# One expert weighting per round moved from ScalarE to VectorE, and one tanh moved behind the eighth gelu, in a gated-linear-attention and mixture-of-experts kernel

## What was changed

In the rounds of steps 3 to 13 the weighting at place e = 6 (the unit with number 4 of the round's eight) is made by VectorE, ahead of its own addition, and no longer by ScalarE between the table load and the exponentials. The tanh of the pair of units 2 and 3 stood at e = 6 ahead of the table load; it now stands at e = 7, behind the eighth gelu and the weighting there, in all rounds. ScalarE's next weighting waits for one more sum, since it writes `ya` in an order shared with VectorE.

```diff
+        def by_vector(step, e):
+            return e == 6 and step < FAR
...
             def weigh_first(u):
                 wait(act, down_done, u + 1)
-                wait(act, mix_done, u - 1)
+
+                wait(act, mix_done, u if u % UNITS == 5 else u - 1)
                 act.activation(ya[u % 2][:, :], y_ps[u % 2][:, 0:P], ACT.Copy,
                                scale=slot[u % RING][:, PA:PA + 1]).then_inc(ya_done, 1)
...
                     if units(k, e, 0) is not None:
                         gelu(units(k, e, 0))
-                    u = units(k, e, -3)
-                    if u is not None and (u % 2 == 1 or u == SLOTS - 1) and e == 6:
-                        silu_tanh(u // 2)
                     if e == 6 and k < FAR:
                         act.preload_act_table_set("natural_log_exp_and_others")
-                    if units(k, e, -2) is not None:
+                    if units(k, e, -2) is not None and not by_vector(k, e):
                         weigh_first(units(k, e, -2))
-                    u = units(k, e, -3)
-                    if u is not None and (u % 2 == 1 or u == SLOTS - 1) and e != 6:
-                        silu_tanh(u // 2)
+
+                    for u in (units(k, 6, -3) if e == 7 else None, units(k, e, -3) if e != 6 else None):
+                        if u is not None and (u % 2 == 1 or u == SLOTS - 1):
+                            silu_tanh(u // 2)
...
+            def weigh_own(u):
+                wait(dve, down_done, u + 1)
+                wait(dve, ya_done, u)
+                dve.tensor_scalar(ya[u % 2][:, :], y_ps[u % 2][:, 0:P], slot[u % RING][:, PA:PA + 1], None,
+                                  ALU.mult).then_inc(ya_done, 1)
...
                     if units(k, e, -2) is not None:
+                        if by_vector(k, e):
+                            weigh_own(units(k, e, -2))
                         add_second(units(k, e, -2))
```

## What the kernel has to compute

```python
xn = _layernorm(x, axis=-1)
s = gla(xn)                 # state = state * g + k v^T ; o = q state ; gate * norm(o) @ Wo

logits = tokens @ router_w.T
topk_vals, topk_idx = jax.lax.top_k(logits, TOP_K)
weights = jax.nn.softmax(topk_vals, axis=-1)
h = jax.nn.gelu(jnp.einsum('td,edf->etf', tokens, w1), approximate=False)
out_all = jnp.einsum('etf,efd->etd', h, w2)
ffn = jnp.sum(weights[:, :, None] * gathered, axis=1)

x = x + s * silu(ffn)
```

## The kernel as it stood

| | before |
|---|---|
| median of 3 runs | 470.4 us (470.2 to 472.08) |
| profiled execution: its time, its span | 470.11 us, 468.2 us |
| PE busy | 355.1 us (76%) |
| VectorE (DVE) busy | 344.5 us (74%) |
| GpSimd (POOL) busy | 307.8 us (66%) |
| ScalarE (ACT) busy | 275.5 us (59%) |
| mean granted TensorE clock | 0.948 |

### One profiled run, no edit

One profiled execution on the slowest core, in us unless ns is written; L12 is line 12 of the kernel. 1 busy time (PEld: TensorE's weight loads), 2 busy tenths in 40 slices (PEclk: granted clock), 3 DMA queues, 4 the chain that ended last, 5 costly groups with the idle time before them and its releaser, 6 DMA issues.

```text
span 468.2 us, 10949 instructions
## 1 busy us (share of the span) xinstructions
PE 355.1 (76%) x2909; PEld 270.7 (58%) x2909; DVE 344.5 (74%) x808; ACT 275.5 (59%) x608; POOL 307.8 (66%) x339
## 2 busy tenths in 40 slices
PE   0543255655679999999999999999999999885730
PEld 0422132222267778787878786978787878753320
DVE  7986878776767685868685868677777768585784
ACT  1583361455165859494858586766767675843361
POOL 5708787777542675848485757584857666777881
PEclk9999999669989999999999999999999999997975
DMA  5889111133220121211111121212121211012668
GB/s 139 251 243 126 52 37 52 58 111 114 76 63 19 32 58 35 53 37 48 47 45 45 45 53 35 54 36 55 35 56 31 59 35 37 18 36 76 249 167 238
DMA packets 49928, 35.79 MB, mean 76 GB/s; under 512 B 6680, under 2 KB 45344, under 8 KB 49872
## 3 DMA queue, kind: packets, MB, share of 16 engines
q1 hardware_dynamic: 44912, 24.83, 20.6%
q0 software_dynamic: 4960, 10.27, 7.2%
HBM read 16.93 MB, written 18.14 MB: 75 GB/s over the span
## 4 chain that ended last, share of the span: by engine, by line
PE 52%; POOL 7%; issue 6%; ACT 5%; DVE 1%; DMA 1%; POOLq 0%; SPq 0%; ACTq 0%; DVEq 0%
PE y_ps L1244 16%; PE state_ps L1171 9%; PE h_ps L1234 4%; PE h_ps L1236 4%; PE h_ps L1235 4%; ACT L621 3%; PE misc_ps L1270 2%; POOL kv L302 2%; PE misc_ps L1111 2%; PE misc_ps L1109 2%; PE misc_ps L1110 2%; PE turn_ps L1214 2%; PE misc_ps L1207 1%; ACT h_act L566 1%; PE misc_ps L1180 1%
## 5 line engine op out<-in xcount | busy, mean ns | idle before, releaser
L442 POOL DMA_INDIRECT mixed<-silu,slot x91 | 93.4, 1026 | 78.2 <-DVE silu L971 65.3
L1244 PE MATMUL y_ps<-w_sb,h_act 128*128 x728 | 100.3, 281 | 0.2
L1244 PEld LDWEIGHTS y_ps<-w_sb,h_act 128*128 128x128 f32 x728 | 88.6, 192 | 2.4 <-issue 1.1
L422 POOL DMA_INDIRECT slots<-row,place_u x64 | 66.2, 1035 | 30.8 <-issue 19.0
L961 DVE SCALAR_TENSOR_TENSOR mix<-y_ps,slot,ya 128x128 f32<-128x128 f32 x91 | 31.8, 349 | 62.2 <-ACT ya L571 62.1
L1234 PE MATMUL h_ps<-slot_t,w_hi 128*128 128x128 f16 x364 | 67.8, 220 | 9.3 <-ACT h_act L566 9.3
L566 ACT ACTIVATE h_act<-h_ps 128x512 f32<-128x512 f32 x91 | 54.6, 602 | 28.9 <-PE h_ps L1236 27.2
L1171 PE MATMUL state_ps<-kv,tri 128*128 128x512 f32 x120 | 65.5, 628 | 5.9 <-DVE qs L901 4.9
L506 ACT ACTIVATE proj<-misc_ps 128x448 f32<-128x448 f32 x64 | 34.7, 542 | 56.7 <-PE misc_ps L1111 56.7
L1235 PE MATMUL h_ps<-slot_t,w_hi 128*128 128x128 f16 x364 | 67.6, 220 | 0.0
L1236 PE MATMUL h_ps<-slot_t,w_lo 128*128 128x128 f16 x364 | 67.6, 219 | 0.0
(11 more groups left out here) (270 smaller groups left out, 797.4 us busy)
## 6 DMA issues: line engine op xcount, KB each, us to landing
slot<-slots SPq DMA_DIRECT2D x91, 65.5 KB, 1.9
xs<-in_L_attn_inputs_dram SPq DMA_DIRECT2D x32, 128.0 KB, 3.0
out_dram<-xs SPq DMA_DIRECT2D x32, 128.0 KB, 2.3
slots<-pad SPq DMA_DIRECT2D x55, 65.5 KB
back<-mixed SPq DMA_DIRECT2D x7, 256.0 KB, 3.8
mixed<-silu,slot POOLq DMA_INDIRECT x91, 2.3
w_raw<-in_L_ffn_w_dram SPq DMA_DIRECT2D x1, 1024.0 KB, 7.6
w_sb<-in_L_ffn_w_dram SPq DMA_DIRECT2D x2, 512.0 KB, 9.5
```

Source lines behind the costliest of these rows:

```text
L422: pool.indirect_dma_start(slots[:, :], bass.IndirectOffsetOnAxis(place_u[:, t:t + 1], 0), row[:, t, :], None).then_inc(sent[t // TILES], 16)
L442: pool.indirect_dma_start(mixed[:, :], bass.IndirectOffsetOnAxis(slot[u % RING][:, TOKEN:TOKEN + 1].bitcast(U32), 0), silu[u // 2 % SILU][ ...
L1244: m = pe.matmul(y_ps[u % 2][:, i * P:(i + 1) * P], h_act[u % 3][:, (2 * i + f) * P:(2 * i + f + 1) * P], w2_sb[f][:, bass.ds(experts[u][i] ...
```

## On the chip

The kernel now needs 1.1% less time.

| | before | after |
|---|---|---|
| median (lowest to highest) | 471.33 us (470.2 to 473.41, 6 runs) | 465.91 us (464.47 to 468.1, 6 runs) |
| ratio after / before | | 0.9888, 95% interval 0.9863 to 0.9912 |
| span of the profiled execution | 468.2 us | 465.4 us |
| one round of the loop | 24.39 us | 23.88 us |
| TensorE's wait for the eighth gelu, in all | 9.3 us | 3.2 us |

The ratio stands for 0.0112 x 471.33 = 5.3 us. The round is read from the starts of ScalarE's first table load in the steps; ten rounds lie between the two lines of each kernel.

A forecast was written before the change was run, and what follows sets the result against it. TensorE was taken to bound the kernel; 0.43 us (tanh) plus 0.27 us (weighting), 0.70 us over ten or eleven rounds, made 6.5 to 7.5 us; with about 1 us kept back, 470.4 - 6.2 = 464.2 us, range 462.3 to 468.2.

The forecast's parts named there:

- The place of the gain: TensorE's wait before the up-projection at e = 1 of the next round, for the eighth gelu: 11 waits, 9.3 us.
- The weighting at 0.27 us: Weighting taken out of ScalarE's exponential block and made by VectorE: 229.15 - 228.88 = 0.27 us a round.
- The tanh at 0.43 us: Tanh taken from ahead of ScalarE's table load: starts at 227.16, load at 227.59, so 0.43 us a round.
- the 1 us that the forecast kept back for other waits: About 1 us taken off the gain for rounds in which another wait takes over.
- Nothing behind it should come later: The tanh behind the eighth gelu delays the ninth gelu by 0.43 us, against its own start 0.70 us earlier.
- the prediction's first sentence: Between steps 3 and 14 TensorE runs almost without a break and bounds the kernel.
- The silu of the moved tanh's pair: VectorE's silu, for which GpSimd waits, was to end about half a microsecond earlier.
- The strongest way to the other side: GpSimd's outer products come late after the moved tanh; TensorE waits equally long at the state products: about 470.5 us.
- The gap of 0.81 us as a ceiling: TensorE's wait before the up-projection in the round shown, 0.81 us, within which the 0.70 us earlier eighth gelu falls.

The follow-up runs named there:

- The kernel with the shorter block: The changed kernel with the exponential e_pos and the one making the heads' 1/deviation left out, output not the reference's: 460.84 us, ratio 0.9769 to the kernel before.

## Looking back

### Why the prediction was right, and where its sum was too large

**Main cause.** The kernel became 5.3 us faster (ratio 0.9888, 0.9863 to 0.9912) since ScalarE's stretch from the start of the seventh gelu of a round to the start of the eighth got 0.56 us shorter (5.40 us before, 4.84 us after), and TensorE waits for that eighth gelu once a round, before the up-projection that writes its bank. This wait fell from 9.3 us in eleven rounds to 3.2 us, by 0.55 us a round, and the round from 24.39 to 23.88 us. It is shown by runs in three ways: with the weighting alone on VectorE the round was 24.13 us, with the tanh alone moved it was 24.13 us too (each about 0.26 us shorter, together 0.51 us, as against 0.50 us in the full change); with the weighting on VectorE but an activation of its size left in its place, and the tanh ahead of the load, the round was 24.42 us and the kernel no faster than before (ratio 1.0005).

**The time forecast: right, 1.7 us too low.** Forecast were 464.2 us, with a range of 462.3 to 468.2 us, and 465.91 us were measured. Of the difference, 0.9 us is the kernel before, which came at 471.33 us in six runs where the forecast started from 470.4 us of three; the rest is the gain, forecast at 6.2 us, measured at 5.4 us between the medians and 5.3 us by the ratio.

**The place of the gain: right.** The prediction took the wait for the eighth gelu as the one gap to win from, with ScalarE's block between the two gelus as its cause.

**The weighting at 0.27 us: right.** It was priced from its start to the start of the next activation. The distance of the two table loads fell from 3.19 to 2.93 us, by 0.26 us.

**The tanh at 0.43 us: the term that was too large.** It was also priced from start to start, but what follows it is a table load. In the kernel before, the tanh begins 0.49 us after the gelu begins, while the gelu (0.60 us) is still ending; the load begins only when the activation ahead of it has ended: at 227.59 us behind a tanh that ends at 227.57 us, and, with the tanh gone, at 227.64 us behind a gelu that ends at 227.63 us. From the seventh gelu's start to the load it is 0.92 us with the tanh and 0.61 us without it. The tanh was worth 0.31 us, and 0.43 us + 0.27 us = 0.70 us should have been 0.57 us. With 0.57 us, and the 1 us that the forecast kept back for other waits, the sum would have been 11 x 0.57 - 1 = 5.3 us in place of 6.2 us. That it meets the measured 5.3 us to the tenth is partly luck: the interval is 4.1 to 6.5 us wide, and the loss elsewhere that the trace shows is nearer 0.6 us than 1 us (below). The Trainium skill's page "ScalarE: Activation LUTs", section "What ACT_TABLE_LOAD costs", says that back-to-back activations overlap by about 93 ns; this trace agrees (0.60 us long, 0.49 us from start to start, 0.11 us). The same section puts a switch of tables at 1283 ns for the load and about 1380 ns for a drain. The load agrees (1.28 us), the drain does not show here: e_neg begins 228.93 - 227.64 = 1.29 us after the load begins, and the load begins when the activation before it ends. The measurement decides: a switch costs the load and the lost overlap at its two ends.

**"Nothing behind it should come later": not quite, it cost 0.05 us a round.** The prediction let the moved tanh delay the ninth gelu by 0.43 us against a start that is 0.70 us earlier. But TensorE's up-projection behind the eighth gelu is earlier too, and what counts is the distance to it. The usual round before and after, the up-projection, then VectorE's next sum and its `qs` (states times queries, which reads the bank that TensorE needs), then the state product of TensorE that waits for `qs`:

```profile
184.14 0.23 PE L1234 MATMUL h_ps<-slot_t,w_hi 128*128 128x128 f16 x1 [0.81 <-ACT h_act L566]
...
185.42 0.35 DVE L961 SCALAR_TENSOR_TENSOR mix<-y_ps,slot,ya 128x128 f32<-128x128 f32 x1
...
189.29 0.68 DVE L901 TENSOR_TENSOR qs<-state_ps,q_dec 128x512 f32<-128x512 f32 x1
...
190.12 0.67 PE L1171 MATMUL state_ps<-kv,tri 128*128 128x512 f32 x1
```

```profile
184.96 0.23 PE L1244 MATMUL h_ps<-slot_t,w_hi 128*128 128x128 f16 x1 [0.25 <-ACT h_act L569]
...
186.55 0.35 DVE L969 SCALAR_TENSOR_TENSOR mix<-y_ps,slot,ya 128x128 f32<-128x128 f32 x1 [0.21 <-ACT ya L575]
...
190.16 0.67 DVE L903 TENSOR_TENSOR qs<-state_ps,q_dec 128x512 f32<-128x512 f32 x1
...
190.98 0.67 PE L1181 MATMUL state_ps<-kv,tri 128*128 128x512 f32 x1 [0.18 <-DVE qs L903]
```

Counted from the up-projection, the sum comes at 1.59 us instead of 1.28 us, as ScalarE's weighting behind the tanh is late; VectorE makes up most of it, but `qs` comes at 5.20 us instead of 5.15 us and the state product at 6.02 us instead of 5.98 us. The product stands at 6.01 to 6.03 us in the usual rounds of all three kernels with the tanh moved, and at 5.97 to 5.98 us in the kernel before and in the two that leave the tanh where it was. So 0.56 us less from gelu to gelu makes a round shorter by 0.50 us. That the tanh's new place causes it follows from this comparison; a run that keeps the gain and moves the tanh elsewhere was not made.

This also limits the prediction's first sentence, that TensorE runs almost without a break and bounds the kernel. The state product starts 0.15 us after `qs` has ended, in the kernel before and in every other that ran, in all of ten rounds looked at in each. That this distance never changes says that TensorE waits for VectorE there once a round, although the view of waits shows nothing of it before the change.

The silu of the moved tanh's pair began at 233.06 us instead of 233.23 us in rounds that are otherwise 0.35 us later, so it comes 0.5 us earlier, as was forecast. The strongest way to the other side, that GpSimd's products come late and TensorE gives the whole gain back at the state products, did not come: in the loop of the changed kernel a product of GpSimd is named as the cause of idle time there only once, with 0.2 us, on a weight load.

**The gap of 0.81 us as a ceiling: too small, without effect here.** With two further activations left out of the block the wait vanished and the round fell by another 0.42 us to 23.46 us, although the view of waits showed only 3.2 / 11 = 0.29 us left. At TensorE's own pace this up-projection starts 0.89 us behind the start of the down-projection ahead of it; in most rounds it was 1.86 us before and 1.31 us after, so 0.97 us and 0.42 us late, where the view gave 0.81 and 0.25 us. About 0.16 us of each delay lies inside the matmuls' listed durations. The Trainium skill's page "Perfetto Trace Analysis", section "Tensor Engine Instruction (MATMUL, LD_WEIGHTS)", says that the end of a matmul in a profile is estimated and not observed; this is in line with the 0.16 us, and the starts were what could be compared.

### What to carry to other kernels

Price an instruction that leaves a chain by the start of what follows it with and without it, not by the distance of the starts in the trace as it is: overlap with its neighbours is lost or won with it, above all beside a table load. When a whole loop gets faster, compare what was moved with the engine that now asks for it earlier, not with the clock of the old trace, and do not take a missing wait before a matmul for slack: compare starts. Where one engine's serial block ends the other's wait once a round, take out of the block whatever has a free place outside it, and check with a run that keeps the block's length and changes the rest. In a loop with many equal rounds, the length of a round from the trace settles differences of a tenth of a microsecond for which whole times spread too widely.

### What the runs showed of the hardware

- A table load between activations does not overlap with them: 0.02 us or less from the end of the activation ahead to the load, and 1.29 or 1.30 us from the load's start to the next activation's, in every kernel shown. Two activations in a row overlap by 0.11 us (gelu and tanh).
- VectorE made the 128x128 weighting from PSUM in 0.35 us, and the sum that reads it started 0.39 us after it; ScalarE's weighting was listed with 0.37 us and moved its block by 0.26 us.
- Eight f32 matmuls of 128x128 and the up-projection behind them start 0.89 us apart when nothing is waited for, though their listed durations last 1.06 us; so up to 0.17 us of a wait behind them is not shown as idle time.
- The loop's first table load stood at 154.44 us in the profiled execution of the kernel before, with a granted clock of 0.87 of 2.4 GHz between 100 and 120 us, and at 156.02 us with 0.76 in the changed one, though the two programs differ little up to there. The kernel with the shorter block had it at 153.98 us with 0.78, so that clock alone does not order the three; the cause was not tested.
